# Keys laid as 11 per partition on 128 partitions plus 36, and rank products, late tables, weight rounding and final sums in another order

**Profile.** The page is one execution under the profiler, slowest core; times in us unless marked ns, Lnnn a source line. Parts: engine busy times, 40 slices in busy tenths (PEclk is TensorE's granted clock), DMA queues, the critical chain, the costliest instruction groups (busy, mean ns, idle before and its releaser), DMA issues.

```text
span 270.9 us, 5475 instructions
## 1 busy us (share of the span) xinstructions
PE 226.9 (84%) x1448; PEld 183.5 (68%) x1449; DVE 139.3 (51%) x499; ACT 115.6 (43%) x269; POOL 113.8 (42%) x199
## 2 busy tenths in 40 slices
PE   6699919898998989899899899699999999996000
PEld 6357718776777867676778688588888888885000
DVE  4436146587676867777666656234334333431034
ACT  3144223543546545445546444255455545543000
POOL 4354020256564676626465754443332233234200
PEclk9979986999999999999999999799999999999555
DMA  6999997989889999975933610322111110000643
GB/s 175 264 234 236 234 253 204 247 211 257 226 230 271 249 219 274 245 213 143 328 107 111 213 27 18 87 73 60 41 45 56 39 40 29 29 23 29 157 111 104
DMA packets 18155, 41.39 MB, mean 153 GB/s; under 512 B 3410, under 2 KB 9278, under 8 KB 18118
## 3 DMA queue, kind: packets, MB, share of 16 engines
q1 hardware_dynamic: 14796, 36.37, 51.1%
q0 software_dynamic: 2624, 3.84, 4.5%
q10 hardware_dynamic: 710, 0.88, 1.4%
HBM read 34.82 MB, written 6.24 MB: 152 GB/s over the span
## 4 chain that ended last, share of the span: by engine, by line
PE 68%; DMA 14%; issue 8%; DVE 6%; POOL 1%; ACT 1%; SPq 1%; DVEq 0%; POOLq 0%; ACTq 0%
PE psum L1076 15%; PE psum L1056 11%; PE psum L1168 10%; DMA w_raw<-in_w_experts 7%; PE psum L1146 6%; PE psum L1147 5%; PE psum L1148 5%; PE psum L1157 5%; PE psum L1044 3%; DMA ctx_sb<-results 3%; DMA x_all<-in_x 3%; PE psum L1065 2%; PE psum L1136 1%; DVE x_all L1006 1%; DVE x_all L1003 1%
## 5 line engine op out<-in xcount | busy, mean ns | idle before, releaser
L608 POOL DMA_INDIRECT results<-y_sb,dest x32 | 30.7, 958 | 54.4 <-DVE dest L967 29.3
L1076 PE MATMUL psum<-ctx_sb,probsT 120*100 120x128 f32 (+1 forms) x384 | 50.7, 285 | 0.7 <-ACT probsT L638 0.7
L1076 PEld LDWEIGHTS psum<-ctx_sb,probsT 120*100 120x100 f32 (+1 forms) x384 | 45.7, 175 | 1.4 <-issue 1.2
L1056 PE MATMUL psum<-ctxT,qT 128*100 128x512 f32 (+1 forms) x96 | 43.1, 586 | 0.4 <-DMA ctxT<-in_ctx_cols 0.4
L978 DVE SCALAR_TENSOR_TENSOR scores<-probs,row_in,psum 128x512 f32<-128x512 f32 x32 | 23.9, 747 | 37.6 <-ACT probs L699 37.4
L551 POOL DMA_INDIRECT slots<-pair_rows,slot_i x32 | 33.6, 1050 | 18.7 <-issue 6.4
L638 ACT ACTIVATE probsT<-psum 120x400 f32<-120x400 f32 (+1 forms) x48 | 20.7, 504 | 42.3 <-PE psum L1065 42.3
L1168 PE MATMUL psum<-w_down,hidT 128*128 x256 | 35.2, 282 | 1.8 <-issue 1.3
L699 ACT ACTIVATE probs<-psum 128x512 f32<-128x512 f32 x32 | 19.1, 597 | 35.0 <-PE psum L1148 35.0
L1168 PEld LDWEIGHTS psum<-w_down,hidT 128*128 128x128 f32 x256 | 31.9, 196 | 2.5 <-issue 2.5
L787 DVE CUSTOM_DVE_ANT_0 scores<-psum,zeros 100x1444 f32<-100x1444 f32 x16 | 26.6, 1661 | 12.2 <-PE psum L1056 12.2
(11 more groups left out here) (136 smaller groups left out, 307.8 us busy)
## 6 DMA issues: line engine op xcount, KB each, us to landing
ctxT<-in_ctx_cols SPq DMA_DIRECT2D x16, 722.0 KB, 10.6
ctx_sb<-in_ctx SPq DMA_DIRECT2D x16, 720.0 KB
w_raw<-in_w_experts SPq DMA_DIRECT2D x16, 256.0 KB, 9.3
row_in<-slots SPq DMA_DIRECT2D x32, 65.0 KB, 1.9
w_down<-in_w_experts SPq DMA_DIRECT2D x4, 512.0 KB, 7.6
slots<-empty SPq DMA_DIRECT2D x8, 195.0 KB
ctx_sb<-results SPq DMA_DIRECT2D x4, 192.0 KB, 5.8
ctx_sb<-results ACTq DMA_DIRECT2D x4, 192.0 KB, 6.1
```

The costliest lines, as they stand in the source:

```text
L608: nc.gpsimd.indirect_dma_start(results, bass.IndirectOffsetOnAxis(ap=dest[:, s:s + 1], axis=0), y_sb[:, s, :], None).then_inc(y_stored[s], 16)
L1056: last = nc.tensor.matmul(scores_ps[0:Q, n:n + m], qT[:, b % 2, :], ctxT[:, b % COL_RING, n:n + m], start=False, stop=True)
L1076: last = nc.tensor.matmul(attn_ps[0:Q, 0:D], probsT[0:rows[c], c, :], ctx_sb[0:rows[c], b % CTX_RING, c, :], start=(c == 0), stop=(c == CH ...
```

**Starting point.**

| what | value |
|---|---|
| time, median of 3 runs | 272.36 us (270.4 to 277.75) |
| profiled execution, its own time | 272.65 us |
| span of the profile | 270.9 us |
| TensorE busy | 226.9 us (84%) |
| VectorE busy | 139.3 us (51%) |
| ScalarE busy | 115.6 us (43%) |
| GpSimd busy | 113.8 us (42%) |
| DMA engines, 12 to 42 us | 0.99 to 1.02 busy, 229 to 247 GB/s |
| DMA engines, 72 to 112 us | 0.93 to 0.94 busy, 240 to 254 GB/s |
| TensorE, 32 to 42 us | 4.45 us busy of 10, granted clock 0.84 |
| TensorE, 42 to 52 us | 9.10 us busy of 10, granted clock 0.82 |
| TensorE, 72 to 112 us | 38.08 us busy of 40, granted clock 1.00 |

**Reference program.**

```python
# B=16 batches, 100 query rows, 1444 keys, D=128; E=8 experts, F=512, top 2; all float32
h = layernorm(x)
att = h @ w_input.T + (h * dot_scale) @ ctx.T - 1e30 * mask
x = x + tanh(g_xattn) * (softmax(att) @ ctx)
h = layernorm(x)
p = softmax(h @ W_router.T)                 # two best experts, gates summing to 1
y = sum(gate_e * (silu(h @ Wg[e].T) * (h @ Wu[e].T)) @ Wd[e].T)   # e: the two best
out = x + tanh(g_ffn) * y
```

**Modification.** The keys are laid as 11 on each of 128 partitions plus a last chunk of 36, instead of 12 on each of 120 partitions plus one partition of 4; so a context load by keys is 128 rows of 5632 bytes and 36 rows of 512 bytes. The context by features is stored in rows of 5888 bytes, of which 5776 are loaded. The rounding of the weights begins in step 4 instead of step 2, x comes in five groups instead of four, and the statistics of batches 8 to 15 are taken one step later. The rank products stand behind the second third of the weighted sum instead of ahead of the first. The tables of rows are made ahead of those of experts, with a semaphore of their own for each. The last four rows of the results come over ScalarE's queue instead of GpSimd's, and all first results are added before any second one.

```diff
-    full, extra = divmod(keys, CHUNKS)
-    rows = [full + (c < extra) for c in range(CHUNKS)]
+    rows = [P] * (CHUNKS - 1) + [keys - P * (CHUNKS - 1)]
...
-ROUNDED = {2: (0,), 3: (1,), 4: (2,), 5: (3,), 6: (4, 5), 7: (6,), 8: (7, 8), 9: (9,), 10: (10, 11), 11: (12,),
-           12: (13,), 13: (14,), 14: (15,)}
+ROUNDED = {4: (0,), 5: (1,), 6: (2, 3), 7: (4,), 8: (5, 6), 9: (7,), 10: (8, 9), 11: (10,), 12: (11, 12), 13: (13,),
+           14: (14, 15)}
...
-        X_GROUPS = [(0, 2), (2, 4), (4, 8), (8, 16)]
+        X_GROUPS = [(0, 2), (2, 4), (4, 8), (8, 12), (12, 16)]
...
             def load_ctx(b):
                 s = b % CTX_RING
-                sp.dma_start(ctx_sb[0:full, s, :, :],
-                             ctx[b, 0:full * CHUNKS, :].rearrange("(p c) d -> p c d", c=CHUNKS)).then_inc(ctx_loaded[s], 16)
-                sp.dma_start(ctx_sb[full:full + 1, s, 0:extra, :],
-                             ctx[b, full * CHUNKS:K, :].rearrange("(p c) d -> p c d", p=1)).then_inc(ctx_loaded[s], 16)
+                sp.dma_start(ctx_sb[:, s, 0:CHUNKS - 1, :],
+                             ctx[b, 0:BODY, :].rearrange("(p c) d -> p c d", c=CHUNKS - 1)).then_inc(ctx_loaded[s], 16)
+                sp.dma_start(ctx_sb[0:TAIL, s, CHUNKS - 1, :], ctx[b, BODY:K, :]).then_inc(ctx_loaded[s], 16)
 
             def load_cols(b):
-                sp.dma_start(ctxT[:, b % COL_RING, :], ctx_cols[b, :, :]).then_inc(col_loaded[b % COL_RING], 16)
+                sp.dma_start(ctxT[:, b % COL_RING, :], ctx_cols[b, :, 0:K]).then_inc(col_loaded[b % COL_RING], 16)
...
                 load_ctx(b + 2)
+                if b == 4:
+                    load_x(4)
...
-            for s in range(YRING):
-                pool.wait_ge(y_stored[s], 16 * (T // YRING))
-            pool.wait_ge(attn_raw, B)
-            nc.gpsimd.dma_start(first_sb[MAIN:Q, :, :], last_pairs(0)).then_inc(rest_loaded[0], 16)
-            nc.gpsimd.dma_start(second_sb[MAIN:Q, :, :], last_pairs(1)).then_inc(rest_loaded[1], 16)
...
+            act.dma_start(first_sb[MAIN:Q, :, :], last_pairs(0)).then_inc(rest_loaded[0], 16)
...
+            act.dma_start(second_sb[MAIN:Q, :, :], last_pairs(1)).then_inc(rest_loaded[1], 16)
...
-            def tile_experts(late):
+            def tile_rows(late):
 
                 nt = LATE if late else EARLY
                 t0 = EARLY if late else 0
                 link(nc.vector.tensor_tensor(reached[:, 0:nt, :], tile_f[:, 0:nt, :],
                                              tile_end[:, :].unsqueeze(1).to_broadcast([Q, nt, E]), ALU.is_ge))
-                link(nc.vector.tensor_reduce(tile_sum[:, 0:nt], reached[:, 0:nt, :], axis=X, op=ALU.add))
-                link(nc.vector.tensor_scalar(tile_expert[:, t0:t0 + nt], tile_sum[:, 0:nt], float(E - 1), None, ALU.min))
-            def tile_rows(late):
-
-                nt = LATE if late else EARLY
-                t0 = EARLY if late else 0
                 link(nc.vector.tensor_tensor(moved[:, 0:nt, :], reached[:, 0:nt, :],
                                              jump[:, :].unsqueeze(1).to_broadcast([Q, nt, E]), ALU.mult))
                 link(nc.vector.tensor_reduce(tile_move[:, 0:nt], moved[:, 0:nt, :], axis=X, op=ALU.add))
@@ -896,6 +889,14 @@
                                                     in1=step_f[:, 0:nt], op0=ALU.add, op1=ALU.add))
                 nc.vector.tensor_scalar(tile_row[:, t0:t0 + nt], tile_at[:, 0:nt], float(DUMMY), None,
                                         ALU.min).then_inc(late_ready if late else early_ready, 1)
+
+            def tile_experts(late):
+
+                nt = LATE if late else EARLY
+                t0 = EARLY if late else 0
+                link(nc.vector.tensor_reduce(tile_sum[:, 0:nt], reached[:, 0:nt, :], axis=X, op=ALU.add))
+                nc.vector.tensor_scalar(tile_expert[:, t0:t0 + nt], tile_sum[:, 0:nt], float(E - 1), None,
+                                        ALU.min).then_inc(experts_ready, 1)
...
-                if 2 <= b and b + 6 < B:
-                    statistics1(b + 6)
+                if 3 <= b and b + 5 < B:
+                    statistics1(b + 5)
...
                 if b == 14:
+                    tile_rows(False)
                     tile_experts(False)
-                    tile_rows(False)
...
                 if n == 5:
+                    tile_rows(True)
+                if n == 6:
                     tile_experts(True)
-                if n == 6:
-                    tile_rows(True)
-
-            def add_results(m):
+
+            def add_first(m):
 
                 part = x_all[:, m * CUT:(m + 1) * CUT, :]
                 dve.wait_ge(first_loaded[m], 16)
                 if m == 0:
                     dve.wait_ge(rest_loaded[0], 16)
+                nc.vector.tensor_tensor(part, part, first_sb[:, m * CUT:(m + 1) * CUT, :], ALU.add).then_inc(first_added, 1)
+
+            def add_second(m):
+
+                part = x_all[:, m * CUT:(m + 1) * CUT, :]
+                dve.wait_ge(second_loaded[m], 16)
+                if m == 0:
                     dve.wait_ge(rest_loaded[1], 16)
-                nc.vector.tensor_tensor(part, part, first_sb[:, m * CUT:(m + 1) * CUT, :], ALU.add).then_inc(first_added, 1)
-                dve.wait_ge(second_loaded[m], 16)
                 dve.wait_ge(first_added, m + 1)
                 nc.vector.tensor_tensor(part, part, second_sb[:, m * CUT:(m + 1) * CUT, :], ALU.add).then_inc(second_added, 1)
...
             for m in range(CUTS):
-                add_results(m)
+                add_first(m)
+            for m in range(CUTS):
+                add_second(m)
...
-                if 4 <= b and b % 2 == 0:
-                    ranks((b - 4) // 2)
...
-                    attend(b - 1, 1, GROUPS)
+                    attend(b - 1, 1, 2)
+                if 4 <= b and b % 2 == 0:
+                    ranks((b - 4) // 2)
+                if b >= 1:
+                    attend(b - 1, 2, GROUPS)
...
                 if k == EARLY:
-                    pe.wait_ge(late_ready, 1)
+                    pe.wait_ge(experts_ready, 2)
...
-    order = np.concatenate([np.arange(rows[c]) * CHUNKS + c for c in range(CHUNKS)])
+    order = np.concatenate([np.arange(P) * (CHUNKS - 1) + c for c in range(CHUNKS - 1)] + [np.arange(P * (CHUNKS - 1), K)])
...
-        "ctx_cols": a["ctx_1024"][:, order, :].transpose(0, 2, 1),
+        "ctx_cols": np.pad(a["ctx_1024"][:, order, :].transpose(0, 2, 1), ((0, 0), (0, 0), (0, -K % 64))),
```

More of the change, by code:

```diff
@@ L64, in build @@
     rows, starts = key_order(K)
-    full = K // CHUNKS
-    extra = K - full * CHUNKS
+    BODY = P * (CHUNKS - 1)
+    TAIL = K - BODY
+    assert 0 < TAIL <= P
     group_start = [starts[g * GROUP] for g in range(GROUPS)] + [K]
@@ L293, in build @@
         late_ready = sem("late_ready")
+        experts_ready = sem("experts_ready")
         scattered = [sem(f"scattered{late}") for late in range(2)]
@@ L1029, in keep_warm @@
                 for _ in range(n):
-                    nc.tensor.matmul(attn_ps[:, 0:P], identity[:, :], identity[:, :], start=True, stop=True)
+                    nc.tensor.matmul(ring_ps[GROUPS - 1][:, (GROUP - 1) * Q:GROUP * Q], identity[:, :], identity[:, 0:Q], start=True, stop=True)
             def transpose_q(b):
@@ L1203, in _ @@
             route(B - 3)
-            pe.wait_ge(early_ready, 1)
+            pe.wait_ge(experts_ready, 1)
             pe.wait_ge(w_lo_done, B)
```

**Outcome.** The edit saved 5.5% of the run time.

The changed kernel took 257.88 us (median of 4 runs, 256.32 to 261.30) against 273.31 us before: ratio 0.945, 95% interval 0.930 to 0.960, or 15.4 us between the medians. Its profile has a span of 259.5 us and belongs to an execution of 261.30 us, 3.4 us over the median, with a granted clock of 0.83 from 12 to 22 and from 112 to 122 us, so single times in its attention stage lie later than in most executions.

What follows compares the result with a forecast made beforehand. Attention was taken as paced by TensorE and, nearly as hard, by the DMA engines. Early stall 8, rank products 3, late tables 2 and end 1 made 14 us off 272.4: 258.5 us predicted, range 251 to 267.

Steps and rivals of the forecast that it cites:

- the early stall: Early attention: ScalarE's 8.98 us and VectorE's 6.87 us waits go by later rounding and statistics; 7 to 9 us gained.
- the rank products: Attention: TensorE's six waits for VectorE's maximum, 5.4 us, mostly go behind the second third of the weighted sum; 3 us counted.
- the late tables: After attention: first late rows land behind VectorE's tables, a 1.88 us transfer; tables one tile earlier give about 2 us.
- the end: Kernel's end: sums wait for GpSimd's 7.68 us load; ScalarE's queue saves about 2 us, half taken back; 1 us counted.
- giving the queue a little: Attention's loads: the new layouts were to help the queue slightly, counted within the 3 us of the rank products.
- The queue as the next limit: Attention: each shorter step's context and weights take some 7.6 us at 240 GB/s, close to the step's 7.5 us.
- the strongest way to the other side: Attention: queue is the true limit, 36 short rows slow it, early gain returns as column and weight waits; about 275 us.
- later first store: Kernel's end: the first store comes later and takes back half of the about 2 us saved by ScalarE's queue.

**Why the prediction was right, and where its sum was not.**

The forecast was 258.5 us, in a range of 251 to 267, and 257.88 us were measured. The waits that it named did go, but that the total came out so closely was partly luck: it counted 8 us for the early stall, 3 for the rank products, 2 for the late tables and 1 for the end, and changed alone or put back alone they measured 6.6 us, 2.9, no more than about 1, and 5.3. One term had the wrong cause, and an end that was counted five times too small made good what the others lacked.

The largest single gain measured is that of the layout of the keys on 128 partitions. Alone (with the wider feature rows, which alone gave a ratio of 1.000) it took 266.8 us against 274.1, 6.6 us less by the ratio (4.5 to 8.8). The same 36.37 MB cost the hardware queue 138.4 us before and 115.2 us with the layouts alone; from 12 to 22 us, with the DMA engines just as busy, it moved 344 GB/s instead of 241. That brought the first weight piece in before ScalarE asked for it. With only the layouts put back the changed kernel took 263.2 us, with only the old rounding 257.7 us. The second gain is the end of the kernel, 5.3 us alone (2.3 to 8.2; 4.4 us in the traces, from the first load of results to the end), so which of these two is larger is not settled. The third is the place of the rank products, 2.9 us. These three add to 14.8 us, beside the 15.4 us measured.

**The early stall, 7 to 9 us.** ScalarE stood 9.0 us for the first weight piece, and VectorE 6.9 us for x. That both waits would go was right, and the size nearly so: step 4's scores started at 39.45 us in the profiled execution, 6.7 us earlier, and at 37.09 us, 9.0 us earlier, in a shorter execution, of the kernel that differs only in its feature rows. The step that failed is the cause: rounding from step 4 on and later statistics were to earn the 8 us, and the new layouts were credited only with "giving the queue a little", within the 3 us of the rank products. With the layouts alone, and rounding and statistics as before, both waits were gone and step 4 started at 39.53 us; with the rounding back in step 2 and the rest of the change kept, the kernel took 257.7 us, no more than the change, and the first piece was rounded at 27.2 us without a wait. With the new order but the old layout the first stall went too, yet that kernel gained 3.2 us only by its ratio: the queue stayed full until 92 us, and in an execution of 269.2 us step 4 started 9.4 us earlier but step 15 only 5.3 us. One weight piece that came 3.40 us late held TensorE there for 3.23 us; what took the rest back is not shown.

**The queue as the next limit, 240 GB/s.** The prediction worked out that the 1.8 MB of a step take 7.6 us, close to TensorE's 7.5 us (with the page's KB taken as 1024 bytes it is 1.86 MB and 7.7 us). 240 GB/s at a share near 1 was the rate of that layout, not of the queue: after the change it moved 248 GB/s at a share of 0.80 from 52 to 72 us. So the strongest way to the other side, waits for columns, did not come. Row by row, a packet of 6144 bytes of the keys took 422 ns before and one of 5632 bytes 263 ns with the layouts alone, and the rows by features, with the same bytes as before, took 280 ns instead of 327. What this rests on within the layout of the keys, the number of partitions, the length of the rows or the leftover's form, was not taken apart. The Trainium skill, SBUF — State Buffer, section on the DMA setup-cost knee, tells to use 128 partitions where DMA is the limit; the trace agrees in direction, 344 against 241 GB/s from 12 to 22 us. The Trainium skill, DMA: Bandwidth & Descriptors, section on why a DMA increments its semaphore by 16, has a load use the largest number of engines up to 16 that divides the slowest dimension of both its sides. By that page of the Trainium skill alone 120 rows would go to 15 engines and one load by keys would be 9% longer per engine (an estimate: 8 rows of 6144 bytes against 8 of 5632). The trace shows more than that: the whole queue's time fell by 17%, though the loads by keys are a third of its bytes, and these loads' own part of it fell from 50.6 to 33.6 us.

**The rank products, 3 us.** Behind the second third of the weighted sum they were to find VectorE's maximum ready. Right in mechanism and, as far as the runs can tell, in size: put back ahead of the weighted sum they made it 261.7 us, 2.9 us over a kernel measured beside it that has only its feature rows as before, and TensorE waits 5.8 us for the maximum again. A cost that the prediction left out stands against it: the new chunks make a step of attention about 0.24 us longer on TensorE, 2.6 us from step 4 to step 15 (85.74 us busy instead of 83.12 for the same 564 products).

**The late tables, 2 us.** Made one tile earlier, the tables were to let the late rows be loaded earlier. TensorE's wait for these rows fell from 2.0 to 0.6 us, and in the profile after it is a scatter of token rows, and no longer the tables, that lets the rows be loaded. No run changed the tables alone. From step 15's scores to the end it took 135.5 us before, 131.0 us with the end alone, and 130.0 to 131.3 us in the changed kernel and its variants with the new layout: what the tables gave the time is no more than about 1 us.

**The end, 1 us.** The mis-sized term: 5.3 us alone. The prediction counted only the slower load on GpSimd's queue that the first sum waited for, 2 us, and took half of it back for a later first store. But before, all eight sums, 5.7 us of them (261.33 to 267.02), stood behind that load. Now the first sum starts 3.2 us after the first load is issued instead of 9.0, the four sums of the first results run while the second results travel, and only the four second sums, 2.9 us (252.71 to 255.62), follow them. From the end of the last sum to the end of the span it is 3.9 us in both kernels (267.02 to 270.9, 255.62 to 259.5), so the later first store took nothing back.

**What to carry to other kernels.**

A full queue is not a rate: before taking GB/s at a busy share near 1 as what the chip gives, compare it with another stretch or another shape of load, since here the same bytes, with the keys on 128 partitions instead of 120, took the queue 17% less time. When a stall on a transfer can go by asking later or by making transfers cheaper, undo each alone in the finished kernel; only one of them may be needed. Where a reduction waits for several loads, count what work stands behind the last load, not only how much earlier that load lands.

**What the runs showed of the hardware.**

The DMA engines showed a share of 1.02 from 12 to 22 us both where they moved 241 GB/s (before) and where they moved 344 (the new layouts alone). A change in one kind of load made others on the same queue shorter too: the rows of 5776 bytes took 327 ns before and 280 ns with the layouts alone. A last chunk of 36 rows was no cheaper for TensorE than one of 128: in the changed kernel its products took 310 ns on average against 279 ns for those of 128 rows, and the weight loads of it and of the next product stood idle 2.4 us from 60 to 110 us, against 0.5 us for the latter before. The granted clock in one stretch differed between executions of the same instructions: from 12 to 22 us it was 0.83 in the kernel before and 1.00 in the one that differs from it only at the end.
